# fp16 halves of the last two layers' weights by casting DMA, negation and adding DMA in a four-layer cross-attention kernel

## The chip, the cores and the metric

The kernel runs on the 8 cores of one Trainium2 chip, four on each die. Every core works on its own 4 of the 32 sequences and exchanges nothing with the others. The metric is the device time of the slowest core, in microseconds (us); lower is better. Each core has TensorE (PE) for matrix products, VectorE (DVE), ScalarE (ACT) and GpSimd (POOL) for the rest, and SyncE (SP), which here only starts transfers. 16 DMA engines per core move data between HBM (device memory) and SBUF (on-chip memory).

## The reference

The input is `x` (32 sequences of 64 tokens, width 256) and a context (64 rows of width 128 per sequence). Four layers follow each other:

- layer 0: attention over the projected context, a sigmoid gate, RMS norm;
- layer 1 ("the second"): rotary self-attention, cross-attention and a gated MLP (width 688), each with two experts chosen by token;
- layers 2 and 3 (the "last two", of one form, each with its own weights):

```
q  = layernorm(x, ln_q) @ Wq * 64**-0.5        # 256 -> 1024, 16 heads of 64
kv = media @ Wkv                               # 128 -> 2048
x  = x + tanh(attn_gate) * (softmax(mask(q @ k.T)) @ v) @ Wo
h  = layernorm(x, ln_ff)
x  = x + tanh(ff_gate) * gelu(h @ W1) @ W2     # 256 -> 1024 -> 256
```

All is float32. The products with Wq, Wo, W1 and W2 are taken in fp16 in three terms: each float32 operand `a` is split into `hi = fp16(a)` and `lo = fp16(a - hi)`, and hi*hi + hi*lo + lo*hi is summed. The kernel must therefore make `hi` and `lo` of each of these weights on the chip.

## The kernel before, in words

The 256 tokens of a core are two groups of 128 rows, g = 0 and 1. Each engine runs its own list of instructions in the order in which it is written out by hand (the calls such as `l1_dense(0)`), and stops at the first instruction whose semaphore is not yet high enough; nothing overtakes on an engine. Names `l1_...` are layer 1, `m_...(n, ...)` are layer n = 2 or 3. The lists of both groups are interleaved, so that one group's work covers the other's waits.

**Weights.** `w2` and `w3` are 128 rows of 10240 float32 columns: 2048 of keys and values (KV), then Wq, Wo, W1 and W2, 2048 each. A part of 2048 columns is 1 MB. The KV part is used in float32. The other four parts of a layer are split in 16 chunks of 128x512: `w_high(n, i)` casts a chunk to its fp16 `hi` (on ACT for n = 2, 3, on DVE for n = 1), and `w_low(n, i)` on POOL subtracts and rounds `lo`. Both halves together take as many bytes as the chunk and are written two chunks below it, so chunk i may be cast only when chunk i-2 has been subtracted. `s_split[n]` counts chunks that are done, and PE waits on it (`split`, `split_weight`).

**Transfers.** SP issues all of them in one queue. Early on it loads layers 0 and 1 and the KV part of w2. When the products with that KV part are done it loads the KV part of w3 to the same place (L345) and then the four parts of w2 (L347). When the last `l1_down` of both groups has been filled by PE, layer 1's weights are dead, and the four parts of w3 go to their place in `wA` (L353). So 4 MB are requested from 50 us and 4 MB from 117 us.

**Around the change.** On DVE, `w_high(1, 6)` and `w_high(1, 7)` are followed by `l1_spread(1)` (keys of group 1, L316), `l1_dense(0)` (residual of group 0, L1345) and `l1_s(1, 0)`, `l1_s(1, 1)` (softmax maxima and shifts of group 1, L1316 to L1330). ACT takes its exponentials from there (`exps`: L923 for the first half of the heads, L918, eight instructions, for the second), and then copies results of PE out of its banks. In layer 2, DVE's list is `m_s`, `m_p` (normalise, L1330 to L1334) and `m_at` (L1437) of both groups. On POOL, `spread_cross` (L316), `w_low`, `m_keys` (L1630), `m_values` (L1641) and the small `rsqrt` (L1584) share one list. Layer norms pass through POOL's `rsqrt`, DVE's `m_rows` (L1398), a transpose on PE and DVE's scaling and splitting (L1403, L1409, L1411).

## Time and profile before

| what | value |
|---|---|
| median of 3 runs | 213.86 us (212.25 to 215.36) |
| profiled execution, first to last instruction (span), slowest core | 208.9 us |
| median less that span | 5.0 us |
| spans of the 8 cores | 204.8 to 208.9 us |
| busy in the span: PE / DVE / ACT / POOL | 170.0 / 139.0 / 114.5 / 110.4 us |
| moved by DMA | 20.30 MB, mean 97 GB/s |

For the profiled execution the page lists its span, and no run time of its own beside it; what lies around the span is taken as the 5.0 us between it and the median. Busy times overlap between engines: a share of 81% for PE does not say that PE sets the end. The chain of waits says that: it is followed back from the last instruction, at each step to what released it. A wait is charged to the releaser that came last.

### The profile page before, as it was taken

Reading aid. Unit: us, or ns where it says so; the run is one execution under the profiler, and the core shown is the slowest. Engines: PE = TensorE matmul, PEld = TensorE weight load, DVE = VectorE, ACT = ScalarE, POOL = GpSimd, SP = SyncE. Lnnn points to the kernel's source line nnn. Section 1 sums busy time; section 2 is a strip of 40 time slices with the busy share of each in tenths; the row PEclk is TensorE's granted clock in tenths of the full one; section 3 lists DMA queues with packets and bytes.
Section 4 is the critical chain, followed back from the end, with each engine's and each line's share of the span. In section 5 each row is a group of like instructions: output and inputs, shape, how many; then the busy total and the mean of one; then the engine's idle time right before and its main releaser. Section 6 shows DMA issues by size and latency. Waiting matters only on the chain.

```text
span 208.9 us, 4593 instructions; the slowest of 8 cores (204.8 to 208.9 us)
## 1 busy us (share of the span) xinstructions
PE 170.0 (81%) x1772; PEld 130.5 (62%) x1772; DVE 139.0 (67%) x281; ACT 114.5 (55%) x342; POOL 110.4 (53%) x104
## 2 busy tenths in 40 slices
PE   0999988969797962899599978887659699889694
PEld 0778866535284530897198766675548488677693
DVE  0053389798887838837775779858784878847641
ACT  2327794268489996667301129664354346783440
POOL 8900367947797469678910149978653663001100
PEclk9999999987999999589999999999988889999999
DMA  6999996000999200000000199400000000000001
GB/s 118 293 338 322 346 343 222 0 0 2 293 285 345 88 0 0 0 3 3 0 0 5 24 300 309 177 3 2 0 0 3 0 3 0 3 0 3 0 3 50
DMA packets 4052, 20.30 MB, mean 97 GB/s; under 512 B 576, under 2 KB 1472, under 8 KB 2112
## 3 DMA queue, kind: packets, MB, share of 16 engines
q1 hardware_dynamic: 4032, 20.02, 30.0%
q8 instruction: 14, 0.23, 0.5%
q14 instruction: 6, 0.05, 0.1%
HBM read 19.75 MB, written 0.26 MB: 96 GB/s over the span
## 4 chain that ended last, share of the span: by engine, by line
PE 43%; DVE 25%; ACT 16%; DMA 5%; issue 5%; POOL 4%; SPq 0%; POOLq 0%; ACTq 0%; DVEq 0%
PE bank_C L363 11%; PE bank_A L363 9%; PE bank_D L363 9%; PE bank_B L363 8%; ACT e L918 5%; DMA wB<-in_w 3%; DVE e L1334 3%; ACT wA L848 3%; DMA cst<-in_constants 2%; DVE pT L1398 2%; POOL stats L1584 2%; ACT km L848 2%; DVE y L1411 2%; DVE k L1371 1%; DVE mx L1316 1%
## 5 line engine op out<-in xcount | busy, mean ns | idle before, releaser
L1620 POOL TENSOR_TENSOR wA<-wA 128x512 f16<-128x512 f32 x34 | 41.6, 1237 | 14.5 <-DVE wA L1394 9.6
L1584 POOL TENSOR_TENSOR stats<-stats,neghalf 128x1 f32<-128x1 f32 x16 | 9.0, 565 | 43.1 <-DVE stats L1204 42.5
L1620 POOL TENSOR_TENSOR wB<-wB 128x512 f16<-128x512 f32 x16 | 19.3, 1234 | 3.2 <-ACT wB L848 3.2
L1394 DVE CAST wA<-wA 128x512 f16<-128x512 f32 x18 | 13.2, 762 | 2.8 <-POOL wA L1620 2.8
L848 ACT ACTIVATE wA<-wA 128x512 f16<-128x512 f32 x16 | 9.8, 630 | 9.4 <-POOL wA L1620 5.6
L1334 DVE TENSOR_TENSOR e<-e,mx 128x512 f32<-128x512 f32 x16 | 14.2, 887 | 0.5
L1589 POOL TENSOR_SCALAR stats<-stats 128x1 f32<-128x1 f32 x8 | 2.4, 302 | 19.7 <-ACT pT L864 19.7
L848 ACT ACTIVATE wB<-wB 128x512 f16<-128x512 f32 x16 | 9.8, 631 | 3.6 <-POOL wB L1620 3.6
L363 PE MATMUL bank_A<-k,wA 128*128 128x128 f16 x96 | 8.1, 266 | 4.2 <-DVE k L1371 4.2
L363 PEld LDWEIGHTS bank_A<-k,wA 128*128 128x128 f16 x96 | 7.8, 123 | 4.5 <-issue 4.5
L1398 DVE TENSOR_SCALAR pT<-x,stats 128x256 f32<-128x256 f32 x8 | 6.5, 810 | 5.3 <-POOL stats L1584 5.3
L1641 POOL TENSOR_TENSOR vm<-wA,cst 128x512 f32<-128x512 f32 x8 | 8.7, 1111 | 1.5 <-PE bank_C L363 1.5
L1443 DVE TENSOR_TENSOR at<-e,at 128x512 f16<-128x512 f32 x8 | 7.2, 926 | 3.0 <-ACT at L1030 3.0
L1630 POOL TENSOR_TENSOR km<-wA,cst 128x1024 f32<-128x1024 f32 x4 | 7.8, 1960 | 2.4 <-PE bank_D L633 1.5
L363 PE MATMUL bank_C<-wA,at 128*128 128x256 f16 (+2 forms) x54 | 8.5, 303 | 0.5 <-ACT at L848 0.3
L363 PE MATMUL bank_D<-wA,k 128*128 128x512 f16 x36 | 8.3, 379 | 0.0
L363 PE MATMUL bank_B<-k,wA 128*128 128x128 f16 x96 | 5.7, 219 | 2.9 <-DVE k L1371 2.9
L923 ACT ACTIVATE e<-e 128x512 f32<-128x512 f32 x8 | 5.1, 635 | 5.3 <-DVE e L1321 5.3
L316 POOL TENSOR_TENSOR k<-kcT,cst 128x1024 f32<-128x1024 f32 x4 | 7.9, 1996 | 0.0
L1254 DVE TENSOR_REDUCE mx<-bank_B 128x1 f32<-128x128 f32 x2 | 0.6, 292 | 11.1 <-PE bank_B L363 11.1
L363 PE MATMUL bank_D<-wA,at 128*128 128x256 f16 (+1 forms) x52 | 7.7, 299 | 0.2 <-ACT at L848 0.2
L363 PE MATMUL bank_B<-wB,at 128*128 128x256 f16 x48 | 6.6, 292 | 1.3 <-DVE at L1443 1.2
(314 smaller groups left out, 498.3 us busy)
## 6 DMA issues: line engine op xcount, KB each, us to landing
wA<-in_w SPq DMA_DIRECT2D x7, 1024.0 KB, 15.3
wB<-in_w SPq DMA_DIRECT2D x6, 1024.0 KB, 12.3
wA<-in_w SPq DMA_DIRECT2D x2, 1536.0 KB, 20.5
wA<-in_w SPq DMA_DIRECT2D x1, 768.0 KB, 15.7
w<-in_w_gate SPq DMA_DIRECT2D x1, 512.0 KB, 5.6
par<-in_params SPq DMA_DIRECT2D x1, 269.0 KB, 6.4
xT<-in_x_T SPq DMA_DIRECT2D x1, 256.0 KB, 4.3
x<-in_x_rows SPq DMA_DIRECT2D x1, 256.0 KB, 6.6
```

Of the source, the lines that this page charges most:

```text
L316: return eng.tensor_tensor(K1[g][:, c], keys, own.unsqueeze(1).unsqueeze(3).broadcast_to(shape), ALU.mult)
L363: last = nc.tensor.matmul(out_ap, lhsT, rhs, start=start and i == 0, stop=stop and i == len(terms) - 1)
L848: return nc.scalar.activation(dst, src, ACT.Copy)
L918: last = nc.scalar.activation(e[c][g][:, own], ps[:, own], ACT.Exp, scale=scale, bias=mx[c][g][:, 2, h:h + 1], accum_out=mx[c][g][:, 1, h: ...
L1334: nc.vector.tensor_tensor(heads(e[c][g][:]), heads(e[c][g][:]), mx[c][g][:, 0, :].unsqueeze(2).broadcast_to([P, NH // NC, S]), ALU.mult).t ...
L1394: nc.vector.tensor_copy(split_parts(n, i)[0], loaded_chunk(n, i)).then_inc(s_high[n], 1)
L1398: nc.vector.tensor_scalar(xn[g], x[g], stats[g][:, 6:7], stats[g][:, 9:10], ALU.subtract, ALU.mult).then_inc(sM[g]["xn"], 1)
L1443: nc.vector.tensor_tensor(lo, e[c][g][:], hi, ALU.subtract).then_inc(sM[g]["h"], 1)
L1584: nc.gpsimd.tensor_tensor(stats[g][:, 9:10], stats[g][:, 8:9], neghalf[:], ALU.pow).then_inc(sems["r"], 1)
L1620: nc.gpsimd.tensor_tensor(lo, loaded_chunk(n, i), hi, ALU.subtract).then_inc(s_split[n], 1)
L1630: nc.gpsimd.tensor_tensor(KM[g][:, c * NJ:(c + 1) * NJ].rearrange("p r b a s -> p (r b) a s"), keys, own, ALU.mult).then_inc(sM[g]["k4"], 1)
L1641: last = nc.gpsimd.tensor_tensor(VM[g][:, b, c * NJ:(c + 1) * NJ, :].rearrange("p r (a d) -> p r a d", a=2), values.unsqueeze(2).broadcast ...
```

## The change

For layers 2 and 3 the 32 casts on ACT and the 32 subtractions on POOL go, and so do SP's eight plain loads of Wq, Wo, W1 and W2. For each of the eight 1 MB parts there are instead three steps:

1. `w_cast`: a DMA issued by POOL reads the float32 part from HBM and writes it as fp16: that is `hi`.
2. `w_minus`: one DVE instruction on 128x2048 fp16 writes `-hi` to the place of `lo`.
3. `w_rest`: a second DMA issued by POOL reads the same float32 part again and adds it into that place: `lo = -hi + w`.

The halves no longer overlap loaded float32 data: all `hi` of a layer stand in the first half of its region, all `lo` in the second. PE waits on the adding DMA of the part it needs. The weights of layer 1 are made as before.

```diff
--- before.py
+++ after.py
@@ -170,9 +170,12 @@
 
 
         WKV = wB
-        W4 = KV4_N + SHIFT * CHUNK
-
-        split_of = {1: (wA, W1_GU, CHUNKS), 2: (wB, WM_Q, WM_CHUNKS), 3: (wA, W4, WM_CHUNKS)}
+        W4 = KV4_N
+
+
+        halves = {n: w.bitcast(F16).rearrange("p (l c) -> p l c", l=2)
+                  for n, w in ((2, wB[:, WM_Q:WM_N]), (3, wA[:, W4:W4 + WM_N - WM_Q]))}
+        split_of = {1: (wA, W1_GU, CHUNKS)}
         K4, V4 = ([wA[:, (i * NT + g) * INNER:(i * NT + g + 1) * INNER] for g in range(NT)] for i in range(2))
 
         cst, par, ids = sb("cst", [P, C_N]), sb("par", [P, A_N]), sb("ids", [P, NT * P + P], I32)
@@ -243,7 +246,10 @@
 
         s_load = {n: sem("load_" + n) for n in ("cst", "par", "ids", "media", "x", "xT", "cT", "w0_mem", "w0_gate")}
         s_w1 = [sem(f"load_w1_{i}") for i in range(len(W1_PARTS))]
-        s_wm = [[sem(f"load_{n}_{i}") for i in range(len(WM_PARTS))] for n in ("w2", "w3")]
+        s_kv = [sem(f"load_{n}_kv") for n in ("w2", "w3")]
+        s_cast = {n: [sem(f"cast_w{n}_{i}") for i in range(len(WM_PARTS) - 1)] for n in (2, 3)}
+        s_rest = {n: [sem(f"rest_w{n}_{i}") for i in range(len(WM_PARTS) - 1)] for n in (2, 3)}
+        s_minus = {n: sem(f"minus_w{n}") for n in (2, 3)}
         s_set = {n: sem("setup_" + n) for n in ("masks", "const", "gates", "media", "pos", "onehot", "vm", "zeros",
                                                 "rope", "shares")}
         s0 = tile_sems("a", "max nb exp rinv p fused ms eps r out")
@@ -268,20 +274,18 @@
 
         def high_wait(eng, n, i):
 
-            if n == 1:
-                eng.wait_ge(s_w1[3 + min(i // GU_CHUNKS, NI // 2)], 16)
-            else:
-                eng.wait_ge(s_wm[n - 2][1 + i * CHUNK // (WM_O - WM_Q)], 16)
+            eng.wait_ge(s_w1[3 + min(i // GU_CHUNKS, NI // 2)], 16)
             if i >= SHIFT:
                 eng.wait_ge(s_split[n], i - SHIFT + 1)
-            elif n == 2:
-
-                for g in range(NT):
-                    use, v, _, _ = counts[f"v{i}.3", g]
-                    eng.wait_ge(filled[use], v)
+
+        def part_of_w(n, i):
+            a, z = (c - WM_Q for c in WM_PARTS[i + 1])
+            return halves[n][:, 0, a:z], halves[n][:, 1, a:z]
 
         def split_weight(n, at, size):
 
+            if n > 1:
+                return [halves[n][:, l, at:at + size] for l in range(2)]
             i, a = divmod(at, CHUNK)
             return [w[:, a:a + size] for w in split_parts(n, i)]
 
@@ -332,7 +336,7 @@
                 sp.dma_start(to, A[src]).then_inc(s_load[name], 16)
 
             parts = [(wA, "w1", c, done) for c, done in zip(W1_PARTS, s_w1)]
-            parts[1:1] = [(wB, "w2", WM_PARTS[0], s_wm[0][0])]
+            parts[1:1] = [(wB, "w2", WM_PARTS[0], s_kv[0])]
             for to, src, (a, z), done in parts:
                 sp.dma_start(to[:, a:z], A[src][:, a:z]).then_inc(done, 16)
 
@@ -342,15 +346,7 @@
                         n, v, _, _ = counts[use, g]
                         sp.wait_ge(filled[n], v)
             a, z = WM_PARTS[0]
-            sp.dma_start(WKV[:, a:z], A["w3"][:, a:z]).then_inc(s_wm[1][0], 16)
-            for (a, z), done in zip(WM_PARTS[1:], s_wm[0][1:]):
-                sp.dma_start(wB[:, a:z], A["w2"][:, a:z]).then_inc(done, 16)
-
-            for g in range(NT):
-                n, v, _, _ = counts["down", g]
-                sp.wait_ge(filled[n], v)
-            for (a, z), done in zip(WM_PARTS[1:], s_wm[1][1:]):
-                sp.dma_start(wA[:, W4 + a - WM_Q:W4 + z - WM_Q], A["w3"][:, a:z]).then_inc(done, 16)
+            sp.dma_start(WKV[:, a:z], A["w3"][:, a:z]).then_inc(s_kv[1], 16)
             for g in range(NT):
                 read(sp, "w2.3", g)
                 sp.dma_start(out[:, g, :], x[g]).then_inc(s_out, 16)
@@ -587,7 +583,7 @@
 
             def m_k(n, g, c):
                 ps, done = fill(pe, f"k{c}.{n}", g)
-                pe.wait_ge(s_wm[n - 2][0], 16)
+                pe.wait_ge(s_kv[n - 2], 16)
                 for i in range(4):
                     f = WM_K + (4 * c + i) * P
                     last = mm(ps[:, i * P:(i + 1) * P], [(WKV[:, f:f + P], cT[g])])
@@ -595,7 +591,7 @@
 
             def m_v(n, g, c):
                 ps, done = fill(pe, f"v{c}.{n}", g)
-                pe.wait_ge(s_wm[n - 2][0], 16)
+                pe.wait_ge(s_kv[n - 2], 16)
                 mm(ps[:], [(cT[g], WKV[:, WM_V + c * 512:WM_V + (c + 1) * 512])]).then_inc(done, 1)
 
             def m_xT(n, g):
@@ -603,7 +599,8 @@
 
             def split(n, until):
 
-                pe.wait_ge(s_split[n], (until - WM_Q) // CHUNK)
+                for done in s_rest[n][:[z for _, z in WM_PARTS].index(until)]:
+                    pe.wait_ge(done, 16)
 
             def parts(t, k):
                 return [t[:, l, k, :] for l in range(2)]
@@ -1101,76 +1098,44 @@
             l1_cq(1)
-            w_high(2, 0)
             l1_squares(0, 2)
-            w_high(2, 1)
             l1_rows(0, 2)
...
             m_q(2, 0, 1)
-            w_high(3, 0)
-            w_high(3, 1)
             m_s(2, 0, 0)
...
             m_q(3, 0, 1)
-            w_high(3, 14)
-            w_high(3, 15)
             m_s(3, 0, 0)
@@ -1392,6 +1357,12 @@
             def w_high(n, i):
                 high_wait(dve, n, i)
                 nc.vector.tensor_copy(split_parts(n, i)[0], loaded_chunk(n, i)).then_inc(s_high[n], 1)
+
+            def w_minus(n, i):
+
+                dve.wait_ge(s_cast[n][i], 16)
+                hi, lo = part_of_w(n, i)
+                nc.vector.tensor_scalar(lo, hi, -1.0, None, ALU.mult).then_inc(s_minus[n], 1)
 
             def m_rows(n, g, i):
                 dve.wait_ge(sM[g]["r"], 2 * (n - 2) + i + 1)
@@ -1484,10 +1455,14 @@
             l1_rope(1, 1)
             w_high(1, 6)
             w_high(1, 7)
+            w_minus(2, 0)
+            w_minus(2, 1)
             l1_spread(1)
             w_high(1, 8)
+            w_minus(2, 2)
             l1_dense(0)
             w_high(1, 9)
+            w_minus(2, 3)
             l1_s(1, 0)
             l1_s(1, 1)
             l1_p(1, 0)
@@ -1528,11 +1503,15 @@
             m_s(2, 0, 0)
             m_s(2, 0, 1)
             m_p(2, 0, 0)
+            w_minus(3, 0)
             m_s(2, 1, 0)
             m_p(2, 0, 1)
+            w_minus(3, 1)
             m_p(2, 1, 0)
             m_s(2, 1, 1)
             m_at(2, 0, 0)
+            w_minus(3, 2)
+            w_minus(3, 3)
             m_p(2, 1, 1)
             m_at(2, 0, 1)
             m_at(2, 1, 0)
@@ -1620,6 +1599,22 @@
                 nc.gpsimd.tensor_tensor(lo, loaded_chunk(n, i), hi, ALU.subtract).then_inc(s_split[n], 1)
 
 
+            def w_cast(n, i):
+
+                a, z = WM_PARTS[i + 1]
+                nc.gpsimd.dma_start(part_of_w(n, i)[0], A[f"w{n}"][:, a:z]).then_inc(s_cast[n][i], 16)
+
+            def w_rest(n, i):
+
+                a, z = WM_PARTS[i + 1]
+                pool.wait_ge(s_minus[n], i + 1)
+                nc.gpsimd.dma_start(part_of_w(n, i)[1], A[f"w{n}"][:, a:z], accum_op=ALU.add).then_inc(s_rest[n][i], 16)
+
+            def w1_free():
+                for g in range(NT):
+                    n, v, _, _ = counts["down", g]
+                    pool.wait_ge(filled[n], v)
+
             def m_keys(g, c):
                 read(pool, f"k{c}.3", g)
                 n, v, _, _ = counts[f"s{c}.2", g]
@@ -1658,15 +1653,23 @@
             l1_cspread(0, 1)
+            w_cast(2, 0)
+            w_cast(2, 1)
+            w_cast(2, 2)
+            w_cast(2, 3)
             w_low(1, 4)
             w_low(1, 5)
             w_low(1, 6)
             l1_spread(1)
             w_low(1, 7)
+            w_rest(2, 0)
+            w_rest(2, 1)
             l1_rsqrt(0, 1)
             l1_cspread(1, 0)
             w_low(1, 8)
             w_low(1, 9)
+            w_rest(2, 2)
+            w_rest(2, 3)
             l1_cspread(1, 1)
...
             l1_rsqrt(0, 2)
-            w_low(2, 0)
-            w_low(2, 1)
...
             m_rsqrt(2, 1, 0)
+            w1_free()
+            w_cast(3, 0)
+            w_cast(3, 1)
+            w_cast(3, 2)
+            w_cast(3, 3)
             m_keys(0, 0)
-            w_low(3, 0)
             m_keys(0, 1)
             m_keys(1, 0)
             m_keys(1, 1)
+            w_rest(3, 0)
+            w_rest(3, 1)
             m_values(0, 0)
-            w_low(3, 1)
             m_values(1, 0)
-            w_low(3, 2)
+            w_rest(3, 2)
+            w_rest(3, 3)
             m_rsqrt(2, 0, 1)
...
-            w_low(3, 15)
             m_rsqrt(3, 0, 1)
```

How the lists move, at three places. First DVE, before the residual of group 0 in layer 1 (`x<-bank_C,shares,x`). Before:

```order
L1394 CAST wA<-wA 128x512 [waits weights_split_1,load_w1_4] x2
L316 TENSOR_TENSOR k_1<-kT,cst 128x1024 [waits drained_B1]
L1394 CAST wA<-wA 128x512 [waits weights_split_1,load_w1_5]
L1345 SCALAR_TENSOR_TENSOR x<-bank_C,shares,x 128x256 [waits filled_C0]
L1347 SCALAR_TENSOR_TENSOR x<-bank_C,shares,x 128x256 [waits b0_res]
L1394 CAST wA<-wA 128x512 [waits weights_split_1,load_w1_5]
L1316 TENSOR_REDUCE mx_1<-bank_D 128x8 [waits filled_D1]
L1321 TENSOR_TENSOR e_1<-bank_D,mx_1 128x512 [waits second1_max]
L1316 TENSOR_REDUCE mx_1<-bank_B 128x8 [waits filled_B1]
```

and now, where `wB<-wB 128x2048` is a negation and `cast_w2_i` the landing of casting DMA i:

```order
L1359 CAST wA<-wA 128x512 [waits weights_split_1,load_w1_4] x2
L1365 TENSOR_SCALAR wB<-wB 128x2048 [waits cast_w2_0]
L1365 TENSOR_SCALAR wB<-wB 128x2048 [waits cast_w2_1]
L320 TENSOR_TENSOR k_1<-kT,cst 128x1024 [waits drained_B1]
L1359 CAST wA<-wA 128x512 [waits weights_split_1,load_w1_5]
L1365 TENSOR_SCALAR wB<-wB 128x2048 [waits cast_w2_2]
L1310 SCALAR_TENSOR_TENSOR x<-bank_C,shares,x 128x256 [waits filled_C0]
L1312 SCALAR_TENSOR_TENSOR x<-bank_C,shares,x 128x256 [waits b0_res]
L1359 CAST wA<-wA 128x512 [waits weights_split_1,load_w1_5]
L1365 TENSOR_SCALAR wB<-wB 128x2048 [waits cast_w2_3]
L1281 TENSOR_REDUCE mx_1<-bank_D 128x8 [waits filled_D1]
L1286 TENSOR_TENSOR e_1<-bank_D,mx_1 128x512 [waits second1_max]
```

Two negations stand ahead of the key spread, one ahead of the residual and one ahead of group 1's first maximum. Second, POOL in the same stretch (`k_0<-kcT,cst` and `k_1<-...` are key spreads, `wA<-wA` is `w_low` of layer 1). Before:

```order
L316 TENSOR_TENSOR k_0<-kcT,cst 128x1024 [waits filled_D0,drained_A0]
L1620 TENSOR_TENSOR wA<-wA 128x512 [waits weights_high_1] x3
L316 TENSOR_TENSOR k_1<-kT,cst 128x1024 [waits drained_B1]
L1620 TENSOR_TENSOR wA<-wA 128x512 [waits weights_high_1]
L1589 TENSOR_SCALAR stats<-stats 128x1 [waits b0_ms]
L1584 TENSOR_TENSOR stats<-stats,neghalf 128x1 [waits b0_eps]
L316 TENSOR_TENSOR k_1<-kcT,cst 128x1024 [waits filled_D1,drained_A1]
```

and now, with four casting DMAs and later the adding ones:

```order
L320 TENSOR_TENSOR k_0<-kcT,cst 128x1024 [waits filled_D0,drained_A0]
L1605 DMA wB<-in_w 128x2048 x4
L1599 TENSOR_TENSOR wA<-wA 128x512 [waits weights_high_1] x3
L320 TENSOR_TENSOR k_1<-kT,cst 128x1024 [waits drained_B1]
L1599 TENSOR_TENSOR wA<-wA 128x512 [waits weights_high_1]
L1611 DMA wB<-in_w 128x2048 [waits minus_w2] x2
L1568 TENSOR_SCALAR stats<-stats 128x1 [waits b0_ms]
L1563 TENSOR_TENSOR stats<-stats,neghalf 128x1 [waits b0_eps]
L320 TENSOR_TENSOR k_1<-kcT,cst 128x1024 [waits filled_D1,drained_A1]
L1599 TENSOR_TENSOR wA<-wA 128x512 [waits weights_high_1] x2
L1611 DMA wB<-in_w 128x2048 [waits minus_w2] x2
```

The casting DMAs wait for nothing but their place in the list; the adding ones wait for DVE's negations. Third, DVE in layer 2 between the normalisation of group 0's second half and group 1's last half. Before:

```order
L1330 TENSOR_REDUCE mx_1<-e_1 128x8 [waits media1_exp]
L1332 RECIPROCAL mx_1<-mx_1 128x8 [waits media1_sum]
L1334 TENSOR_TENSOR e_1<-e_1,mx_1 128x512 [waits media1_rinv]
L1316 TENSOR_REDUCE mx_1<-bank_B 128x8 [waits filled_B1]
L1319 TENSOR_SCALAR mx_1<-mx_1 128x8 [waits media1_max]
L1437 TENSOR_TENSOR at<-bank_D,at 128x512 [waits drained_D0]
L1332 RECIPROCAL mx_1<-mx_1 128x8 [waits drained_B1]
L1334 TENSOR_TENSOR e_1<-e_1,mx_1 128x512 [waits media1_rinv]
```

and now (a first negation stands a few rows earlier, ahead of group 1's first maximum):

```order
L1365 TENSOR_SCALAR wA<-wA 128x2048 [waits cast_w3_1]
L1295 TENSOR_REDUCE mx_1<-e_1 128x8 [waits media1_exp]
L1297 RECIPROCAL mx_1<-mx_1 128x8 [waits media1_sum]
L1299 TENSOR_TENSOR e_1<-e_1,mx_1 128x512 [waits media1_rinv]
L1281 TENSOR_REDUCE mx_1<-bank_B 128x8 [waits filled_B1]
L1284 TENSOR_SCALAR mx_1<-mx_1 128x8 [waits media1_max]
L1408 TENSOR_TENSOR at<-bank_D,at 128x512 [waits drained_D0]
L1365 TENSOR_SCALAR wA<-wA 128x2048 [waits cast_w3_2]
L1365 TENSOR_SCALAR wA<-wA 128x2048 [waits cast_w3_3]
L1297 RECIPROCAL mx_1<-mx_1 128x8 [waits drained_B1]
L1299 TENSOR_TENSOR e_1<-e_1,mx_1 128x512 [waits media1_rinv]
```

Three more negations of layer 3's weights stand between the normalisations, the last two ahead of the reciprocal of group 1's second half. Their casting DMAs are issued by POOL once layer 1's `down` products are filled, after `m_rsqrt(2, 1, 0)` and ahead of `m_keys(0, 0)`.

## Rows read from the trace of the kernel before

**Rows 1.** Page: the chain of waits, shares of the span by engine.
```profile
PE 43%; DVE 25%; ACT 16%; DMA 5%; issue 5%; POOL 4%; SPq 0%; POOLq 0%; ACTq 0%; DVEq 0%
```

**Rows 2.** Page, costliest groups: count, busy us, mean ns, idle before and releaser.
```profile
L1620 POOL TENSOR_TENSOR wB<-wB 128x512 f16<-128x512 f32 x16 | 19.3, 1234 | 3.2 <-ACT wB L848 3.2
...
L848 ACT ACTIVATE wB<-wB 128x512 f16<-128x512 f32 x16 | 9.8, 631 | 3.6 <-POOL wB L1620 3.6
```

**Rows 3.** Chain of waits in order of time: start us, us, what.
```profile
50.04 6.76 DMA wB<-in_w
...
58.66 1.25 ACT e L918 x8
...
77.25 0.52 ACT wB L848
```

**Rows 4.** Timeline of DVE, 25 to 125 us: start, us, instruction, idle before.
```profile
47.75 0.76 DVE L1394 CAST wA<-wA 128x512 f16<-128x512 f32 x2
...
54.26 0.42 DVE L1394 CAST wA<-wA 128x512 f16<-128x512 f32 x1
54.59 0.69 DVE L1316 TENSOR_REDUCE mx<-bank_D 128x8 f32<-128x512 f32 x1
...
56.63 1.11 DVE L1319 TENSOR_SCALAR mx<-mx 128x8 f32<-128x8 f32 x1
...
81.42 1.34 DVE L1369 CAST k<-y 128x512 f16<-128x512 f32 x1
82.79 1.52 DVE L1371 TENSOR_TENSOR k<-y,k 128x512 f16<-128x512 f32 x1
...
103.29 1.52 DVE L1371 TENSOR_TENSOR k<-y,k 128x512 f16<-128x512 f32 x1
```

**Rows 5.** Timeline of POOL, whole span.
```profile
37.89 3.95 POOL L316 TENSOR_TENSOR k<-kcT,cst 128x1024 f32<-128x1024 f32 x2
...
79.09 6.24 POOL L1620 TENSOR_TENSOR wB<-wB 128x512 f16<-128x512 f32 x5
...
119.25 0.55 POOL L1584 TENSOR_TENSOR stats<-stats,neghalf 128x1 f32<-128x1 f32 x1 [12.04 <-DVE stats L1204]
...
148.70 5.89 POOL L1620 TENSOR_TENSOR wA<-wA 128x512 f16<-128x512 f32 x5
```

**Rows 6.** SP's line 353: issue ns min/median/max, starts; then issue to landing.
```profile
L353 SPq DMA_DIRECT2D wA<-in_w x4: 328/433/1855, 117.3 to 118.7; - x4
...
DMA to landing us min/median/max: 7.0/12.0/15.3
```

**Rows 7.** Timeline of DVE, 124 to 209 us.
```profile
131.80 1.70 DVE L1334 TENSOR_TENSOR e<-e,mx 128x512 f32<-128x512 f32 x1
...
137.31 0.20 DVE L1332 RECIPROCAL mx<-mx 128x8 f32<-128x8 f32 x1 [2.29 <-ACT e L918]
...
148.77 1.24 DVE L1398 TENSOR_SCALAR pT<-x,stats 128x256 f32<-128x256 f32 x1 [0.66 <-POOL stats L1584]
...
151.37 0.92 DVE L1409 CAST y<-y 128x256 f16<-128x256 f32 x1
152.32 1.25 DVE L1411 TENSOR_TENSOR y<-y 128x256 f16<-128x256 f32 x1
...
161.59 1.23 DVE L1398 TENSOR_SCALAR pT<-x,stats 128x256 f32<-128x256 f32 x1 [0.66 <-POOL stats L1584]
162.74 1.64 DVE L1443 TENSOR_TENSOR at<-e,at 128x512 f16<-128x512 f32 x1
...
190.66 0.41 DVE L1398 TENSOR_SCALAR pT<-x,stats 128x256 f32<-128x256 f32 x1 [0.66 <-POOL stats L1584]
...
197.20 0.29 DVE L1409 CAST y<-y 128x256 f16<-128x256 f32 x1
197.53 0.43 DVE L1411 TENSOR_TENSOR y<-y 128x256 f16<-128x256 f32 x1
...
202.09 0.69 DVE L1443 TENSOR_TENSOR at<-e,at 128x512 f16<-128x512 f32 x1 [0.65 <-ACT at L1030]
```

52 lines of the change are left out of this document (removed).

## The prediction

> **What bounds the kernel now.** I read the shares of the chain of waits first [rows 1]: PE has 43%, DVE 25%, ACT 16%, POOL 4%. No engine is the bound; it is a relay between PE, DVE and ACT, in which POOL hardly appears. Next the costliest groups [rows 2]: one layer's 16 subtractions keep POOL busy for 19.3 us and its 16 casts keep ACT busy for 9.8 us, and layer 3 has as many again. So about 39 us of POOL and 20 us of ACT go, yet that is busy time. Third, the chain in order of time [rows 3]: near 50 us it waits for the KV load, from 58.66 on it runs through ACT's exponentials and copies, and of all the casts on ACT it holds one piece of 0.52 us. Last the timelines of DVE, POOL and SP's loads [rows 4 to 7], for what each new step meets where it now stands.
>
> The profiled execution is taken as its span of 208.9 us plus 5.0 us around it, 213.9, which is the median of the runs shown; I add differences to 213.86.
>
> **What goes.** (a) The cast of 0.52 us on the chain [rows 3]: -0.5. The other casts and SP's eight issues stand beside waits for PE: nothing.
>
> (b) DVE instructions that POOL's subtractions stretch. Of layer 2's, POOL runs five from 79.09 to 85.33 [rows 5]; under them the cast of layer 1's MLP input takes 1.34 us at 81.42 and its remainder 1.52 us [rows 4], and PE waits for both. The like of the first takes 0.42 alone [rows 4], that of the second 0.69 [rows 7]. That is 0.92 + 0.83 = 1.75 us, and it comes twice, the second pair ending with the row at 103.29 [rows 4]: -3.5. From 148.70 POOL subtracts layer 3's chunks for 5.9 us [rows 5]; there the normalisation takes 1.24 instead of 0.41, the split 0.92 and 1.25 instead of 0.29 and 0.43; after 161.59 it is 1.23 instead of 0.41 and 1.64 instead of 0.69 [rows 7]. The sum is 0.83 + 0.63 + 0.82 + 0.82 + 0.95 = 4.05 us, all of it ahead of products that PE waits for: -4.05. With POOL's part gone nothing else holds these inputs; next in line is PE.
>
> **What comes, layer 1.** POOL is free for the first casting DMA at 37.89 + 3.95 = 41.84 [rows 5]. No row shows what POOL pays to issue one. SP pays 0.33 to 1.86 us [rows 6]; I take 1.0, between the two, and let POOL's 4 us of issues pass unpriced: `w_low(1, 4)` starts 4 us later, but DVE needs it only at 47.75 [rows 4].
>
> When does a casting DMA land? No row shows one. The nearest is the plain load of the same 1 MB: the four from 117.35 land between 7.0 us after the first issue and 15.3 us after the last, at 118.7 [rows 6], that is at 124.4 and at 134.0, so one each 3.2 us. The KV load takes 6.76 from its issue [rows 3], which agrees. A lower end for the spacing is that 3.2 too, since the same bytes leave HBM, unless writing half as many helps; for the upper end nothing here excludes twice it, 6.4, if casting halves the rate of an engine. I take 3.2. The four land at 49.8, 53.0, 56.2 and 59.4; the KV load, issued at 50.04 on SP's queue, puts its own 1 MB among them, which moves the last to 62.6.
>
> DVE ends `w_high(1, 7)` at 48.5 [rows 4], and its next work now stands behind these landings. A negation: casts take 0.29 us for 256 columns [rows 7] and 0.42 for 512 [rows 4], 0.13 per 256 more, so 0.42 + 6 x 0.13 = 1.20 for 2048; ends are 0.42 and four times 0.69, 2.76. The fourth negation ends at 62.6 + 1.2 = 63.8. Behind it stands the maximum that began at 54.59 [rows 4]: DVE is 9.2 us late. ACT's exponentials start at 58.66 [rows 3], and their shifts were ready at 56.63 + 1.11 = 57.74 [rows 4], so 0.9 of that is slack: **+8.3 us**. ACT has next to no gaps from 58.66 to the third transpose, so it cannot make it up. The residual of group 0 and PE's copy of the KV products are late too, but by less. Group 0's norm on POOL stands behind two adding DMAs, likewise inside it.
>
> The Trainium skill, "VectorE: DVE Perf Modes", section "The perf-mode tier table", gives 693 ns for a one-input operation on 2048 bf16 elements. By that figure the sum would be about 1.5 us smaller than by the 1.20 from the rows. No run before the change shows such a row.
>
> **What comes, layer 2.** POOL's casting DMAs for layer 3 follow the `rsqrt` that ends at 119.8 [rows 5]; with 1.0 for the first issue they land at 127.8, 131.0, 134.2 and 137.4 on the old clock. Two negations go in ahead of the work after 131 us, 2.4 us. The last two stand ahead of the reciprocal that waited for ACT until 137.31 [rows 7]; DVE is free for them near 137.4, so they end at 139.9 against 137.31 + 2.4 = 139.7: +0.2. Each also meets POOL's key spreads, as the product at 131.80 does, which took 1.70 instead of 0.69 [rows 7]: +1.0 for one such meeting. **+3.6 us**.
>
> The adding DMAs are issued by about 64 us and 142 us. Wq of layer 2 is first needed near 117 us, that of layer 3 near 166, the rest later still; even 6.4 us each, four take 26. They cost nothing unless one takes over 20 us. POOL's wait for the fourth negation of layer 3, 139.9, and two issues end at about 142, where its next `rsqrt` was already waiting for DVE.
>
> **Sum**: -0.5 - 3.5 + 8.3 + 3.6 - 4.05 = +3.85, so 213.86 + 3.85 = **217.7 us**.
>
> **The rivals.**
> (R1) Casting halves the rate, spacing 6.4. The first then lands 3.2 later and each next one 3.2 more, so the fourth comes 12.8 later: DVE in layer 1 loses 12.8 more. In layer 2 the fourth lands at 150.2 against DVE being there at 138.7: 11.5 more. 217.7 + 24.3 = **242.0 us**. The place is DVE's waits for the fourth cast of each layer, and it decides as soon as the spacing is above 3.3. For it: an engine has a conversion to do that no load here had. Against it: the plain loads already wait for HBM, and half as many bytes are written. That the DMA is cut into small pieces comes out here too.
>
> (R2) The casts are there when DVE asks. Then layer 1 pays four negations, 4.8 less the slack of 0.9, against the 4.0 gained; layer 2 pays 2.4 + 0.1 + 1.0 against 4.05: 213.86 - 0.1 - 0.55 = **213.2**. With negations of 0.42 it is 1.68 - 0.9 - 4.0 and 0.84 + 1.0 - 4.05, together -5.4: **208.4**. With nothing paid at all, -8.05: 205.8. For it: from 42 to 50 us no other transfer of this core runs. Against it: the first landing took 6.76 and 7.0 us in both places where the queue had been empty, and DVE is there 6.7 us after the first issue.
>
> The Trainium skill, "DMA: Bandwidth & Descriptors", section "Anatomy of one DMA", has a DMA issued by GpSimd take 2.0 us plus bytes/436e3. By that estimate the first cast lands 4.4 us and the fourth some 12 us after issue, near 54.5, and R2's 213.2 holds. The trace disagrees for plain loads: 7.0 for the first and 3.2, not 2.4, for each further one [rows 6].
>
> **How the numbers follow.** My forecast (casts at the plain rate hold DVE up; 213.9 to 222, from spacings up to 3.7 and issue costs from 0.33 to 1.86) gets 0.42, R1 with all slower spacings 0.33, R2 0.25. The predicted time is the forecast's, 217.7. The range is 209 to 243: below 209 lies the part of R2 in which negations are nearly free, above 243 a rate worse than half. A measurement of this kernel tells 2% from no change, here 4.3 us, so the borders are 209.6 and 218.1. Faster: half of R2, 0.14. Within 2%: the other half and half of the forecast, 0.32. Slower: half of the forecast and R1, 0.54.
>
> **What would show it.** Right: negations of which the second to the fourth in layer 1 wait for the DMA, the fourth starting near 62; group 1's maximum 9 us later than 54.59; the two splits of layer 1's MLP input at 0.4 and 0.7 us; PE's first product of layer 2 about 4 us later than at 117. Wrong: negations that wait for nothing (R2); landings more than 4 us apart (R1); negations far from 1.2 us; PE waiting for an adding DMA; POOL's issues well over 2 us each, which would hold up `w_low(1, 4)` and so DVE itself.

## The result, and the profile after the change

The changed kernel takes 222.19 us (median of 5 runs, 220.33 to 236.08) against 213.86 (212.25 to 215.36): ratio 1.0433, interval 1.0373 to 1.0492. The forecast was 217.7. The profiled execution's slowest core, core 3, has a span of 219.7 us against 208.9; all rows of the changed kernel below are core 3's unless it is said otherwise. Sizes of terms are read from traces, totals are medians of all timed runs, and ratios leave out the runs in which the cores of one die took longer at a lower granted clock, so that a ratio can differ from the quotient of the medians beside it.

The two spans lie 10.8 us apart and the two medians 8.3. In the runs that list both, the time lies 1.7 to 1.9 us above the slowest span (221.53 beside 219.7 here), and not 5.0 as was taken for the kernel before: its profiled execution was a faster one than its median. Differences between the two traces therefore add up to 10.8.

The page after: the chain of waits by engine (before: [rows 1]).

```profile
PE 43%; DVE 21%; ACT 13%; DMA 11%; POOL 6%; issue 5%; SPq 0%; POOLq 0%
```

POOL's busy time fell from 110.4 to 82.3 us, although some 12 us of DMA issues came in, and ACT's from 114.5 to 97.2: about the 39 and 20 us of work that the forecast named are gone. The chain still grew: DMA's share went from 5 to 11%, that of the DMAs into `wB` alone from 3.2 to 9%.

Layer 1 on DVE, in the timeline of the changed kernel (start, duration, engine, line, operation, tiles; in brackets the idle time before it and what ended it):

```profile
49.86 1.01 DVE L1365 TENSOR_SCALAR wB<-wB 128x2048 f16<-128x2048 f16 x1 [0.55 <-DMA wB<-in_w]
53.24 1.06 DVE L1365 TENSOR_SCALAR wB<-wB 128x2048 f16<-128x2048 f16 x1 [2.36 <-DMA wB<-in_w]
...
58.51 0.69 DVE L1365 TENSOR_SCALAR wB<-wB 128x2048 f16<-128x2048 f16 x1 [2.74 <-DMA wB<-in_w]
...
62.74 1.32 DVE L1365 TENSOR_SCALAR wB<-wB 128x2048 f16<-128x2048 f16 x1 [2.29 <-DMA wB<-in_w]
63.98 0.68 DVE L1281 TENSOR_REDUCE mx<-bank_D 128x8 f32<-128x512 f32 x1
```

All four negations (L1365) wait for their cast, 7.9 us in all, and group 1's first maximum starts at 63.98; before it was 54.59 [rows 4], so it is 9.4 us late. Where PE takes up the KV product, and its first product of layer 2, after:

```profile
61.65 1.13 PE L359 MATMUL bank_A<-cT,wB 128*128 128x128 f32 x8 [1.76 <-DMA wB<-in_w]
...
121.42 1.50 PE L359 MATMUL bank_C<-y,wB 128*128 128x128 f16 x24
```

Before, PE took up the KV product at 56.94, and its first product of layer 2 was

```profile
117.10 1.50 PE L363 MATMUL bank_C<-y,wB 128*128 128x128 f16 x24
```

So up to layer 2 the change costs 4.3 us. At the first split of layer 1's MLP input DVE is still 9.3 us late (90.70 against 81.42). This split has two instructions and comes twice; POOL used to stretch both pairs to 1.34 and 1.52 us [rows 4]. Now they run freely and give 3.5 us back. The first pair:

```profile
90.70 0.43 DVE L1334 CAST k<-y 128x512 f16<-128x512 f32 x1
91.16 0.69 DVE L1336 TENSOR_TENSOR k<-y,k 128x512 f16<-128x512 f32 x1
```

The other 1.5 us come from PE. The 48 products behind the first split, before and after:

```profile
84.46 5.28 PE L363 MATMUL bank_A<-k,wA 128*128 128x128 f16 x48 [4.24 <-DVE k L1371]
```
```profile
92.00 2.84 PE L359 MATMUL bank_A<-k,wA 128*128 128x128 f16 x48 [2.60 <-DVE k L1336]
```

PE's granted clock is 0.50 (1.2 GHz) from 84.4 to 89.8 before, behind a stretch in which PE stood for 4.24 us, and 1.00 (2.4 GHz) from 91.9 to 94.9 after, behind one of 2.60. Of the 2.44 us that this gives, 0.99 goes into a wait for DVE's normalisation; PE is 7.5 us late at these products and 6.1 at the next 48 (96.74 against 90.67).

The rest of the loss arises in layer 2's attention. First place, POOL's timeline, then DVE's, then PE's (L1605 issues casting DMAs, L1625 is a key spread, L1380 the first half of the split of the attention's input):

```profile
124.07 2.27 POOL L1605 DMA_DIRECT2D wA<-in_w  x4
126.32 3.79 POOL L1625 TENSOR_TENSOR km<-wA,cst 128x1024 f32<-128x1024 f32 x2
```
```profile
126.68 3.58 DVE L1380 CAST y<-y 128x256 f16<-128x256 f32 x1
```
```profile
130.87 2.57 PE L359 MATMUL bank_A<-y,wB 128*128 128x128 f16 x24 [3.76 <-DVE y L1382]
```

A cast that takes 0.29 us alone takes 3.58: it ends 0.15 us after the second of two spreads. Before, it was

```profile
122.36 1.03 DVE L1409 CAST y<-y 128x256 f16<-128x256 f32 x1
```

Second place, the same core 14 to 20 us later (L1611 issues adding DMAs, L1636 is a value spread, L1299 the normalisation, L1369 the centring ahead of the transpose, L1563 POOL's `rsqrt`). POOL:

```profile
136.73 4.19 POOL L1625 TENSOR_TENSOR km<-wA,cst 128x1024 f32<-128x1024 f32 x2 [6.63 <-PE bank_D L630]
140.87 1.82 POOL L1611 DMA_DIRECT2D wA<-in_w  x2
142.35 2.40 POOL L1636 TENSOR_TENSOR vm<-wA,cst 128x512 f32<-128x512 f32 x2
...
154.55 1.78 POOL L1611 DMA_DIRECT2D wA<-in_w  x2
155.79 1.13 POOL L1563 TENSOR_TENSOR stats<-stats,neghalf 128x1 f32<-128x1 f32 x1
156.32 4.57 POOL L1636 TENSOR_TENSOR vm<-wA,cst 128x512 f32<-128x512 f32 x4
```

and DVE:

```profile
139.10 2.38 DVE L1365 TENSOR_SCALAR wA<-wA 128x2048 f16<-128x2048 f16 x1
...
142.34 2.97 DVE L1299 TENSOR_TENSOR e<-e,mx 128x512 f32<-128x512 f32 x1
...
156.96 4.10 DVE L1369 TENSOR_SCALAR pT<-x,stats 128x256 f32<-128x256 f32 x1 [1.25 <-POOL stats L1563]
```

The last took 1.12 us before at the same place of the program, though four value spreads ran there as well. POOL and DVE before:

```profile
142.44 4.13 POOL L1641 TENSOR_TENSOR vm<-wA,cst 128x512 f32<-128x512 f32 x4
```
```profile
142.51 1.12 DVE L1398 TENSOR_SCALAR pT<-x,stats 128x256 f32<-128x256 f32 x1 [0.66 <-POOL stats L1584]
```

PE's granted clock is 0.84 over the 30 us from 121 on, after idle stretches such as the 3.76 us behind the first hold, where it was 1.00 in the like stretch before (117 to 147). Up to the first of the two marks that follow, the same 411 matmuls keep PE busy for 32.8 us against 27.4.

Two marks on PE bound what this stage costs, the first MLP product of group 1 in layer 2 and the like attention product in layer 3:

```profile
169.51 1.50 PE L359 MATMUL bank_D<-y,wB 128*128 128x128 f16 x24 [1.70 <-DVE y L1382]
...
183.98 1.51 PE L359 MATMUL bank_D<-y,wA 128*128 128x128 f16 x24
```

Before they were

```profile
153.72 1.66 PE L363 MATMUL bank_D<-y,wB 128*128 128x128 f16 x24 [3.15 <-DVE y L1411]
...
173.14 1.50 PE L363 MATMUL bank_D<-y,wA 128*128 128x128 f16 x24
```

So the change is 15.8 us late at the first, 11.5 more than at the start of layer 2, and 10.8 late at the second. The gains of [rows 7] come, the splits at 0.29 and 0.43 us, the centring at 0.41; but the three that stand from 148.77 to 152.32 before, 2.3 us together, lie ahead of the first mark and are already in the 11.5. Between the marks only the two from 161.59 on are left, 1.8 us. Most of the rest of the 5.0 us gained there is PE's clock, 0.82 from 153.7 to 173.1 before and 1.00 from 169.5 to 184.0 after: 24 matmuls of `wB` and `at` take 4.25 us before and 2.78 after.

### The profile page after: what moved, and what is told of

It reads as the page before. It is cut to its first block, busy times and chain, and to the rows that moved or that the text cites. A ratio compares the mean times of both kernels' runs of the same rounds, so it can differ in the third digit from the quotient of the medians.

```text
span 219.7 us, 4539 instructions; the slowest of 8 cores (213.0 to 219.7 us)
## 1 busy us (share of the span) xinstructions
PE 171.6 (78%) x1772; PEld 129.3 (59%) x1772; DVE 138.7 (63%) x289; ACT 97.2 (44%) x310; POOL 82.3 (37%) x88
## 4 chain that ended last, share of the span: by engine, by line
PE 43%; DVE 21%; ACT 13%; DMA 11%; POOL 6%; issue 5%; SPq 0%; POOLq 0%
PE bank_C L359 10%; PE bank_D L359 9%; DMA wB<-in_w 9%; PE bank_A L359 8%; PE bank_B L359 8%; ACT e L915 4%; DVE e L1299 4%; DVE pT L1369 2%; DMA cst<-in_constants 2%; DVE y L1380 2%; DVE mx L1281 2%; ACT km L845 2%; POOL k L320 2%; ACT vm L845 1%; DVE y L1249 1%
## 5 line engine op out<-in xcount | busy, mean ns | idle before, releaser
L1563 POOL TENSOR_TENSOR stats<-stats,neghalf 128x1 f32<-128x1 f32 x16 | 9.6, 602 | 60.5 <-DVE stats L1169 59.9
L1599 POOL TENSOR_TENSOR wA<-wA 128x512 f16<-128x512 f32 x18 | 22.0, 1232 | 10.4 <-DVE wA L1359 10.4
L1299 DVE TENSOR_TENSOR e<-e,mx 128x512 f32<-128x512 f32 x16 | 18.1, 1130 | 0.6
L1636 POOL TENSOR_TENSOR vm<-wA,cst 128x512 f32<-128x512 f32 x8 | 9.0, 1404 | 7.8 <-PE bank_C L359 7.8
L1359 DVE CAST wA<-wA 128x512 f16<-128x512 f32 x18 | 9.6, 560 | 2.8 <-POOL wA L1599 2.8
L1369 DVE TENSOR_SCALAR pT<-x,stats 128x256 f32<-128x256 f32 x8 | 7.0, 875 | 5.9 <-POOL stats L1563 5.9
L1625 POOL TENSOR_TENSOR km<-wA,cst 128x1024 f32<-128x1024 f32 x4 | 8.0, 2018 | 6.6 <-PE bank_D L630 6.6
L1365 DVE TENSOR_SCALAR wB<-wB 128x2048 f16<-128x2048 f16 x4 | 4.1, 1021 | 7.9 <-DMA wB<-in_w 7.9
L359 PE MATMUL bank_A<-y,wB 128*128 128x128 f16 x72 | 5.6, 245 | 3.8 <-DVE y L1382 3.8
L1219 DVE TENSOR_REDUCE mx<-bank_B 128x1 f32<-128x128 f32 x2 | 0.6, 293 | 11.5 <-PE bank_B L359 11.5
L1414 DVE TENSOR_TENSOR at<-e,at 128x512 f16<-128x512 f32 x8 | 5.3, 688 | 3.9 <-ACT at L1027 3.8
L359 PE MATMUL bank_A<-k,wA 128*128 128x128 f16 x96 | 5.7, 219 | 2.6 <-DVE k L1336 2.6
L359 PEld LDWEIGHTS bank_A<-y,wB 128*128 128x128 f16 x72 | 5.1, 111 | 4.0 <-issue 4.0
L915 ACT ACTIVATE e<-bank_B,mx 128x64 f32<-128x64 f32 x24 | 7.1, 331 | 0.0
L845 ACT ACTIVATE pT<-bank_D 128x512 f32<-128x512 f32 (+1 forms) x8 | 4.5, 564 | 5.8 <-PE bank_D L399 3.4
```

The lines of the kernel that those rows point to most:

```text
L359: last = nc.tensor.matmul(out_ap, lhsT, rhs, start=start and i == 0, stop=stop and i == len(terms) - 1)
L845: return nc.scalar.activation(dst, src, ACT.Copy)
L915: last = nc.scalar.activation(e[c][g][:, own], ps[:, own], ACT.Exp, scale=scale, bias=mx[c][g][:, 2, h:h + 1], accum_out=mx[c][g][:, 1, h: ...
L1299: nc.vector.tensor_tensor(heads(e[c][g][:]), heads(e[c][g][:]), mx[c][g][:, 0, :].unsqueeze(2).broadcast_to([P, NH // NC, S]), ALU.mult).t ...
L1359: nc.vector.tensor_copy(split_parts(n, i)[0], loaded_chunk(n, i)).then_inc(s_high[n], 1)
L1369: nc.vector.tensor_scalar(xn[g], x[g], stats[g][:, 6:7], stats[g][:, 9:10], ALU.subtract, ALU.mult).then_inc(sM[g]["xn"], 1)
```

## The experiments

The kernel before was timed beside each batch: 214.8 us for the first four kernels, 214.2 for kv_first, casts_between, small_dmas and all_three, 212.8 for drain, tiny_only, three_drain and no_minus, 214.8 for slots. So totals of different batches are set side by side only to 1 or 2 us.

**Which layer's weights?** In each of the first two kernels one layer's weights are made the new way and the other's the old. For layer 2's alone:

```diff
-        split_of = {1: (wA, W1_GU, CHUNKS)}
+        split_of = {1: (wA, W1_GU, CHUNKS), 3: (wA, W4, WM_CHUNKS)}
...
-            w_cast(3, 0)
...
+            w_low(3, 0)
```

> Only layer 2's weights are made by casting DMA, negation and adding DMA; layer 3's are loaded, cast on ScalarE and subtracted on GpSimd as before. Theory T (the miss of some 4 us lies in layer 2's attention, where VectorE instructions are held by GpSimd's long runs of DMA issues, key and value spreads): this kernel pays what was predicted for layer 1, 8.3 - 0.5 - 3.5 = +4.3 us, so about 218 us, ratio 1.02. Rival U (the miss lies in layer 1: the waits for casting DMAs cost more than the predicted 8.3): near the full change, about 221 to 222, ratio 1.035 or more.

Measured: 219.25 us, ratio 1.018 (1.001 to 1.034).

> Only layer 3's weights are made the new way; layer 2's as before. Theory T: +4 us against the kernel before, about 218, with a normalisation of layer 2's second norm that takes 3 to 4 us instead of 1.1 and a cast after the first casting DMA of 3 us or more. Rival U: about what was predicted for this half, 3.6 - 4.05 = -0.5, so 213 to 214 us, ratio 0.995 to 1.00.

Measured: 216.99 us, 1.016 (1.006 to 1.025). Both halves cost, as theory T has it; U falls. The long holds are on all eight cores of the second kernel: the cast takes 3.79 to 3.81 us and the centring 4.10. The two ratios less 1 make 3.4 of the change's 4.3%; each has an interval of about 1% or more to either side.

**Layer 1: does only DVE's wait count?** The negations of layer 2's weights and their adding DMAs go behind the last of layer 1's chunks; the casting DMAs stay.

```diff
             w_high(1, 17)
+            w_minus(2, 0)
...
             w_low(1, 17)
+            w_rest(2, 0)
```

> The changed kernel with layer 2's four negations moved on VectorE behind the last cast of layer 1's weights (about 76 us), where their casting DMAs landed long before, and the four adding DMAs behind GpSimd's last subtraction of layer 1. If VectorE's waits for the casts cost what was predicted, 8.3 us less up to 2.8 for four negations that still stand on VectorE: 5.5 to 8 us less than the changed kernel, so 214 to 217 us; group 1's first maximum back near 55 us. Rival V (the waits were cover that another wait, the load of keys and values that now lands 12 us after its issue, would fill): at most 3 us less, 219 or more.

Measured: 221.96 us, 1.038 (1.023 to 1.053), next to no gain. DVE's maximum is back at 54.08 on core 3, but PE on the same core:

```profile
61.38 2.05 PE L359 MATMUL bank_A<-cT,wB 128*128 128x128 f32 x8 [6.90 <-DMA wB<-in_w]
```

PE stands 6.9 us for the KV load of layer 3, which was under way together with the casts, and goes on at 61.38 as in the change (61.65); its first product of layer 2 is at 120.90, 0.5 us ahead of the change. Rival V holds: layer 1 is held in two ways at once, and taking one away shows only the other. So next the casting DMAs themselves were issued after the KV load was in:

```diff
-            w_cast(2, 0)
...
             l1_cspread(1, 1)
+            w_cast(2, 0)
```

(with the others, and with the two moves of the run above).

> The change with layer 2's four casting DMAs issued only behind the fourth cross key spread on POOL (near 60 us, when the KV load of layer 3 is in), its negations behind the last cast of layer 1's weights on DVE, its adding DMAs behind POOL's last subtraction of layer 1. Theory K: layer 1 loses by the two ways of one collision, DVE waiting for casts or, with the casts as early but the negations late, the KV load pushed from 6.8 to some 12 us; with the casts behind it neither is left. Group 1's first maximum is at 54.6 again, the KV load takes about 7 us, and the first product of layer 2 comes near 114 to 117 (117.1 before, less 4 gained, up to 3.4 given for the negations). Time 215 to 218. Rival L: what layer 1 lost comes from the casts' bytes as such, and goes with them to where they now run; the first product of layer 2 stays at 120 or later, time 221 or more.

Measured: 217.42 us (216.78 to 217.9), beside 214.24. On its core 3 the maximum starts at 53.90. PE there:

```profile
55.64 1.13 PE L359 MATMUL bank_A<-cT,wB 128*128 128x128 f32 x8 [1.09 <-DMA wB<-in_w]
...
116.39 1.50 PE L359 MATMUL bank_C<-y,wB 128*128 128x128 f16 x24
```

The 1.09 us wait is the 1.08 of before. From minus2_late, which stays at 221.96, this kernel differs only in the place of the casting DMAs. Layer 2 starts 5.0 us earlier than in the change; theory K holds and L falls. The holds of layer 2 are all still there on this core (3.56, 2.97 and 4.10 us). On cores 0, 1, 5 and 6 of the same run L1369 has at most 1.13, and these have spans of 206.4 to 210.1 against 214.9 to 215.4 on the four with 4.10: with these holds or without them is a matter of 5 us or more.

**Layer 2: where do the holds come from?** First the adding DMAs of layer 3 were moved behind the last `rsqrt` of layer 2:

```diff
-            w_rest(3, 0)
...
             m_rsqrt(2, 1, 1)
+            w_rest(3, 0)
```

> The changed kernel with layer 3's four adding DMAs moved on GpSimd behind all value spreads and the second reciprocal root of layer 2. Theory T: the normalisation behind the reciprocal root goes from 4.1 us back to 1.1 and group 1's last normalisations lose less; 3 to 5 us less than the changed kernel, so 217 to 219 us. Rival W (the stretched instructions come from the key and value spreads themselves, whatever stands between them): no change, 221 to 222.

Measured: 217.68 us, 1.018 (1.002 to 1.033), 4.5 less than the change; L1369 is at 1.12 or 1.13 on all cores, L1380 still at 3.58 or 3.59. T holds again, W falls. Then, from this kernel on, the four casting DMAs of layer 3 between the first key spread and the second:

```diff
-            w_cast(3, 0)
...
             m_keys(0, 0)
+            w_cast(3, 0)
```

> The kernel rest3_late (layer 3's adding DMAs late) with one more move: layer 3's four casting DMAs stand between the first and the second key spread on POOL, not ahead of both. Theory G: DVE's split cast L1380 took 3.58 us because it was asked for just after a run of two key spreads with no gap had begun; issuing a DMA does not hold DVE. Now one spread of 1.9 us has ended or ends under it, and four issues of 2.3 us in all stand behind it: L1380 takes 1.1 us or less, and the time is 2 to 3 us below rest3_late's, about 215. Rival I: the issues of DMAs hold DVE as the spreads do, or are what makes the hold long; then L1380 takes 2.5 us or more and the time stays at 217 to 218 or rises.

Measured: 216.02 us, 1.011 (1.003 to 1.019). POOL and DVE of its core 3:

```profile
120.97 1.89 POOL L1625 TENSOR_TENSOR km<-wA,cst 128x1024 f32<-128x1024 f32 x1 [1.56 <-PE bank_D L630]
122.80 2.28 POOL L1605 DMA_DIRECT2D wA<-in_w  x4
```
```profile
121.95 1.05 DVE L1380 CAST y<-y 128x256 f16<-128x256 f32 x1
```

The cast falls to 1.05 us, released when the first spread ends, with DMA issues running right behind: issuing does not itself hold DVE. Theory G holds on L1380. The time fell by 1.7 us where 2 to 3 were expected, and the intervals of the two ratios overlap; key spreads now catch other DVE work, a normalisation for 2.39 us on every core.

Is it the issue time on POOL, or the adding DMAs' bytes? Four tiny DMAs in the old places of the adding ones, the real ones late:

```diff
+            def w_small(i):
+                pool.wait_ge(s_minus[3], i + 1)
+                nc.gpsimd.dma_start(small[:, i * 16:(i + 1) * 16], A["w3"][:, WM_Q:WM_Q + 16]).then_inc(s_small, 16)
```

> rest3_late with four tiny casting DMAs (128 x 16 elements each, into a buffer that nothing reads, with the same waits) in the places that layer 3's adding DMAs had in the change. It keeps their issue time on POOL and takes away their bytes. Theory G: the holds L1299 2.97 and L1369 4.10 came from the value spreads that the issues pushed under them, so both come back (2.9 to 3.0 and near 4.1) and the time returns to about 222. Rival B: the bytes, or SBUF writes, of the adding DMAs did it; then L1369 stays at 1.1 to 1.2, L1299 at 1.4 to 1.6, and the time at 217 to 218.

Measured: 218.66 us, 1.020 (1.009 to 1.032), and L1371 (the old L1369; lines stand two lower here) at most 1.13 on every core. **G fell in the form I had given it**: on L1371 the issue time that pushes the spreads does not bring the hold back. But B does not hold either. On this kernel's core 3, near 142 us, a tiny issue stands directly ahead of two value spreads. POOL, then DVE:

```profile
142.29 0.55 POOL L1617 DMA_DIRECT2D small<-in_w  x1 [0.18 <-issue]
142.85 2.04 POOL L1642 TENSOR_TENSOR vm<-wA,cst 128x512 f32<-128x512 f32 x2
```
```profile
142.85 2.60 DVE L1301 TENSOR_TENSOR e<-e,mx 128x512 f32<-128x512 f32 x1
```

DVE is held through both spreads, for 2.60 us where rest3_late has 1.58 at most. So it is on cores 0, 4 and 6 (2.60 each), and on cores 1, 2, 5 and 7 the next small instruction, L1286, takes 2.00 us through both, where the same shape takes 0.17 elsewhere. A hold through a run thus needs no bytes of an adding DMA. What is different at L1371 shows in the rows there, again of core 3:

```profile
153.51 1.14 POOL L1617 DMA_DIRECT2D small<-in_w  x2
154.75 0.56 POOL L1565 TENSOR_TENSOR stats<-stats,neghalf 128x1 f32<-128x1 f32 x1
```
```profile
155.35 1.12 DVE L1371 TENSOR_SCALAR pT<-x,stats 128x256 f32<-128x256 f32 x1 [0.68 <-POOL stats L1565]
```

The short issues end at 154.65 and the `rsqrt` starts 0.10 later, with 0.56 us as usual. In the change it started at 155.79, before the issues ended at 156.33, its input already there, and took 1.13. On core 5 of the change, with a span of only 213.0 us, `rsqrt` starts at 152.83, just as the issues end (151.08 + 1.78 = 152.86), and takes 0.61; there L1369 takes 1.13 us. The 24 cores of the profiles of the change, of minus2_late and of kv_first divide in the same way without an exception: on 14 `rsqrt` starts some 0.5 us before the issues end and L1369 takes 4.10; on 10 it starts as they end and L1369 takes 1.13.

This gave theory S: a run of POOL instructions that begins stacked behind a DMA issue leaves DVE no way in until the whole run is over; a run that begins on an empty POOL lets it in after one instruction. The test is an added empty moment, and its control the same instruction without the wait:

```diff
+            def drain(k):
+                nc.gpsimd.memset(gap[:, k:k + 1], 0.0).then_inc(s_gap, 1)
+                pool.wait_ge(s_gap, k)
...
             w_cast(3, 3)
+            drain(1)
...
             w_rest(3, 1)
+            drain(2)
...
             w_rest(3, 3)
+            drain(3)
```

> The change with one addition on POOL: behind the last of each group of DMA issues of layer 3 (behind the fourth cast, the second and the fourth adding DMA) a memset of one column, and POOL waits for its semaphore before it goes on. Theory S: a POOL instruction that starts stacked behind a DMA issue, its inputs already there, leaves no gap up to the end of the unbroken run, and DVE, asking in it, is held for the whole run; with POOL empty for a moment after the issues the gaps between spreads are back. Expected: L1380 falls from 3.58 to about 1.9 to 2.3 (to the end of the first key spread), L1369 from 4.10 to 1.13 on every core, L1299's 2.97 near 142 to 1.6 or less; the time 3 to 6 us below 222, some 216 to 219. Rival W: the holds come from where the spreads stand in time or from the adding DMAs' traffic; a wait of a few tenths changes nothing, the holds stay and so does 222.

> The same memsets as in drain, without POOL's wait for them. Theory S: the next instruction is still stacked behind the issue, so the holds of 3.58 and 4.10 stay and the time is 221 to 223. If the holds go here as well, it is the extra instruction or the shift in time and not the empty moment.

Measured: **214.61 us with the wait, 221.96 without it**, on one chip (before: 212.83; ratios 1.021, 1.004 to 1.038, and 1.058, 1.045 to 1.071). POOL and then DVE with the wait, core 7:

```profile
151.57 0.77 POOL L1616 MEMSET gap<- 128x1 f32 x1
152.42 0.56 POOL L1565 TENSOR_TENSOR stats<-stats,neghalf 128x1 f32<-128x1 f32 x1
152.96 4.12 POOL L1642 TENSOR_TENSOR vm<-wA,cst 128x512 f32<-128x512 f32 x4
```
```profile
126.35 1.90 DVE L1382 CAST y<-y 128x256 f16<-128x256 f32 x1
128.28 2.00 DVE L1384 TENSOR_TENSOR y<-y 128x256 f16<-128x256 f32 x1
...
153.01 1.12 DVE L1371 TENSOR_SCALAR pT<-x,stats 128x256 f32<-128x256 f32 x1 [1.42 <-POOL stats L1565]
```

and without it, core 3:

```profile
153.34 0.77 POOL L1616 MEMSET gap<- 128x1 f32 x1
153.45 1.17 POOL L1565 TENSOR_TENSOR stats<-stats,neghalf 128x1 f32<-128x1 f32 x1
153.99 4.61 POOL L1641 TENSOR_TENSOR vm<-wA,cst 128x512 f32<-128x512 f32 x4
```
```profile
124.30 3.63 DVE L1382 CAST y<-y 128x256 f16<-128x256 f32 x1
127.96 0.42 DVE L1384 TENSOR_TENSOR y<-y 128x256 f16<-128x256 f32 x1
...
140.01 3.00 DVE L1301 TENSOR_TENSOR e<-e,mx 128x512 f32<-128x512 f32 x1
...
154.66 4.10 DVE L1371 TENSOR_SCALAR pT<-x,stats 128x256 f32<-128x256 f32 x1 [1.29 <-POOL stats L1565]
```

On all eight cores L1382 takes 1.89 or 1.90 against 3.62 or 3.63, and the longest L1371 1.13 against 4.10. All DMAs, bytes and positions are the same; S holds and W falls, and with it B. How POOL keeps DVE out inside the chip no run shows. The negation's 2.38 us stays on seven of the eight cores: the key spread that catches it has no DMA issue directly ahead. The rows also correct my expectation at one point: counted to the end of the remainder L1384 the split takes 3.93 us with the wait and 4.08 without, for the second half is now caught by the second spread. Of the 7 us, 3.0 come from L1371 and 2.3 from L1301 (0.69 with the wait), by these two cores. Another part is PE's between them: its granted clock is 0.89 with the wait (145 to 154) and 0.66 without (143 to 152), and it is busy for 7.7 us with 103 matmuls against 8.9 with 98.

The Trainium skill, "SBUF — State Buffer", section "SBUF: two separate sides", has VectorE and GpSimd share a pair of ports that is an exclusive lock: whoever starts first has it for one whole instruction. By that rule a hold ends with the value spread under way, after 1.03 us at most. The trace agrees with the wait (1.12 for 0.41) and not without it: 4.10 us span four spreads. Here the measurement decides.

**All moves together.** kv_first, rest3_late and casts_between in one kernel:

> The moves of kv_first, of rest3_late and of casts_between together. If they are independent (theories K and G), the gains add: 222 less 4.5 (layer 3's adding DMAs), 2 to 3 (layer 3's casts), 4 to 7 (layer 2's casts): 208 to 212, below the kernel before at 213.9. By L and I it is 216 or more.

Measured: 212.22 us beside 214.24, 0.996 (0.992 to 0.999): the gains add, to just above the upper end of the 208 to 212 expected for independent moves. With the empty moments behind the two groups of casts as well (`drain(1)` behind `w_cast(2, 3)`, `drain(2)` behind `w_cast(3, 3)`):

> all_three (212.2) with the memset and the wait behind the fourth cast of layer 2 and of layer 3. Theory S: there only the second key spread and two subtractions of layer 1 stand directly behind issues, each next to a wait anyway, so little is left to gain: 211 to 212.5. Rival W: the same, 212.2 or a few tenths more.

Measured: 211.88 us beside 212.83, ratio 1.007 (1.004 to 1.010). Against all_three no difference can be claimed, as expected.

**What do the negations cost?** In this kernel, all_three otherwise, `w_minus` is not called, and the second DMA waits for the first and does not add (the low halves are then a second copy of the high ones).

> all_three with the eight negations left out and the second DMA of each piece as a plain casting one behind the first, so layers 2 and 3 use the high half twice; only the time counts. By the rows of all_three the four of layer 2 take 2.8 us together next to DVE's casts of layer 1, the four of layer 3 some 3 to 5 with their holds, of which perhaps half is on the path: 208 to 210. If they are all on the path, 206 to 207; if they are hidden, 212.

```diff
-            w_minus(2, 0)
...
-                pool.wait_ge(s_minus[n], i + 1)
-                nc.gpsimd.dma_start(part_of_w(n, i)[1], A[f"w{n}"][:, a:z], accum_op=ALU.add).then_inc(s_rest[n][i], 16)
+                pool.wait_ge(s_cast[n][i], 16)
+                nc.gpsimd.dma_start(part_of_w(n, i)[1], A[f"w{n}"][:, a:z]).then_inc(s_rest[n][i], 16)
```

Measured: 206.01 us beside 212.83: 5.9 less than three_drain's 211.88 in the same batch, and 6.2 less than all_three's 212.22. That is most of what the eight take in all_three where they stand (3.4 us for layer 2's four; 3.0 to 4.4 for layer 3's, with one of 2.38 on four of the eight cores), and near the 206 to 207 expected if all are on the path. The second DMA is changed here too, so the last kernel keeps every instruction of all_three and moves seven negations to where DVE waits:

```diff
             w_high(1, 15)
+            w_minus(2, 0)
+            w_minus(2, 1)
             w_high(1, 16)
...
             l1_cp(1, 1)
+            w_minus(2, 2)
             l1_gu(0, 0)
+            w_minus(2, 3)
...
             m_at(2, 0, 1)
+            w_minus(3, 1)
...
             m_h(2, 0, 1)
+            w_minus(3, 2)
+            w_minus(3, 3)
```

> all_three with seven of the eight negations moved into stretches in which DVE waits anyway: two of layer 2's in the 1.65 us in which it waits for POOL ahead of the cast of chunk 16, one each in the 1.67 and 2.09 us in which it waits for ACT in layer 1's MLP, one of layer 3's in 1.25 us ahead of the third attention split, two in 1.60 us within layer 2's MLP. Theory N: negations cost time only where DVE does not wait anyway; nothing else differs from all_three, so the time falls towards that without negations (206.0, with a kernel before at 212.8): 206.5 to 209, faster than before by 2% or more. Rival O: what no_minus saved was the second DMA's read-back or POOL's waits for the negations, not DVE's time; then 211 to 213.

Measured: **207.02 us** beside 214.84, ratio **0.977** (0.965 to 0.989), faster than the kernel before and than the change; the interval leaves open whether by the 2% that was expected. What the group of negations of layer 2's weights takes (ns min, median, max), core 1:

```profile
L1365 DVE TENSOR_SCALAR wB<-wB x4: 686/687/687, 76.1 to 93.0; 128x2048 f16<-128x2048 f16 x4
```

N holds and O falls: the cost was DVE's own time on the path. Whether empty moments would add to this kernel, or help behind the adding DMAs of layer 1, was not tried.

## Why the prediction was right and wrong

Its direction and its range held. Its size did not: +3.85 us forecast, +8.3 measured between the medians, +10.8 between the two traces, in which the stages below are read. The 5.0 us that it took for what lies around the span were too many (1.8), but that moves no term of the sum.

- **Layer 1, +8.3 - 0.5 - 3.5 = +4.3.** Measured +4.3 at the first product of layer 2, and in part by luck. The fourth negation started at 62.74 (forecast near 62), the maximum was 9.4 us late (9.2), and the splits take 0.43 and 0.69. But at the first split 7.8 us should have been left and 9.3 were: the 0.9 of slack and the 0.5 for the cast are not seen. PE's granted clock, 1.00 where it had been 0.50, gave the 1.5 us back, and the forecast has no term for it. Smaller errors cancel as well: the issues took 0.55 to 0.80 us each, 2.4 for the four, not 1.0 each, the negations 0.69 alone and up to 1.32 beside POOL, not 1.20, and the third cast landed near 58.5, not 56.2. The explanation was incomplete as well: I had the KV load delay the casts, and did not see that the casts delay the KV load by 4.7 us, which alone holds layer 1 almost as long (120.90 in minus2_late against 121.42).
- **Layer 2, +3.6: this step failed.** Up to group 1's MLP product the change lost 11.5 us more, with 2.3 of the late gains already in it; the forecast for the same stretch is 3.6 - 2.3 = 1.3. The negations did not wait for their casts, which was the part that I had worked out with care. The term that was mis-sized is the "+1.0 for one such meeting" with key spreads. I priced it from a row in which DVE is caught by a run that it can enter between two instructions [rows 7]. The change puts DMA issues directly ahead of three such runs and holds of 3.58, 2.97 and 4.10 us take the place of 1.03, 1.70 and 1.12 us; a negation is caught for 2.38. PE's lower clock in the idle stretches' wake comes on top, and has no term either. The three waits of the drain kernel take 7.35 us back.
- **Late gains, -4.05.** The five durations fell as forecast. The 5.0 us gained between the two marks are not this term, though they look like it: 1.8 of the 4.05 fall there, and most of the rest is PE's clock, 0.82 before and 1.00 after.
- **Adding DMAs, 0.** PE never waits for one: right. But their issues were priced by what waits on POOL, and they cost through what POOL runs next: moving layer 3's four saved 4.5 us.
- **R1 (half the rate)** fell: negations are ready 3.4, 5.3 and 4.2 us apart, but the KV load's megabyte is among them, and 12.9 us for four megabytes is 3.2 us each, the plain rate. Taken alone, the sign "landings more than 4 us apart" would have misled. **R2** fell in layer 1 and held in layer 2, where it was not what set the time.
- **The 693 ns** of the Trainium skill, "VectorE: DVE Perf Modes", section "The perf-mode tier table": the trace agrees, 0.69 us for 2048 elements alone. My 1.20 from the rows was the wrong one; it took a slope from casts with float32 on one side.
- **4.4 us to the first landing**, the estimate from the Trainium skill, "DMA: Bandwidth & Descriptors", section "Anatomy of one DMA": the first negation, at 49.86, had waited 0.55 us for a cast issued from 42.00 on, so some 7.8 us, and the shortest landing of the eight casts is 7.1, near the 7.0 of the plain loads [rows 6]. Here too the measurement decides.

## What to carry to other kernels

Before you put a DMA issue on POOL, look at which POOL instructions follow it, and whether DVE asks for something while they run: in this kernel the price was not the 0.6 us of the issue but a hold over the whole run behind it, and one awaited memset cut the hold to one instruction. Transfers started early delayed the load that was awaited in the same microseconds (by 4.7 us), so start them behind that load. Work that is added to a relay of engines costs about its full duration, or little, by the slot in which it stands (ratios 0.996 and 0.977 with the same instructions). And before you call a stage forecast right, look at PE's granted clock on both sides of it.

## What the runs showed of the hardware that I had not expected

- An instruction of DVE can be held for four POOL instructions in a row (4.10 instead of 1.12 us), if their run began stacked behind a DMA issue; 7.35 us of kernel time hung on three waits. The issue can be a tiny one (0.55 us, 128x16 elements: 2.60 us through two spreads).
- Casting DMAs of 1 MB are issued by POOL in 0.55 to 0.80 us each (median 0.55 to 0.57), adding ones in 0.9.
- Four casting DMAs of 1 MB delay a plain load beside them: the KV load took 12.0 us to land instead of 6.8, and PE took up its product at 61.65 instead of 56.94.
